# Layer 1's left and right weight splits moved to another unit, with the first bias put between the masks

### What does this kernel compute?

```python
for l in range(2):
    m_left  = einsum('bsh,oh->bso', h, W_left[l])
    m_right = einsum('bsh,oh->bso', h, W_right[l])
    u_left  = einsum('bih,bjh->bij', h, m_left) / sqrt(H)
    u_right = einsum('bih,bjh->bij', h, m_right) / sqrt(H)
    u = u_left * adj_tri + u_left * diag_mask + u_right * swapaxes(adj_tri, 1, 2)
    e = exp(u) * adj
    attention = e / (sum(e, axis=2, keepdims=True) + 1e-10)
    h_lin = einsum('bsh,oh->bso', h, W_lin[l]) + b_lin[l]
    ctx = matmul(attention, h_lin)
    h = relu(layer_norm(ctx, ln_a[l], ln_b[l]))
x = layernorm(x + h)
```

### Which lines change?

ScalarE makes the high parts of layer 1's left and right weights ahead of the linear weights' instead of behind them. VectorE makes their low parts in unit 1, one behind the second bias and one behind the third, instead of at the end of unit 0. In units 1 and 2, and in the last but one, VectorE adds the first bias between the two masks instead of behind both. The counts in the waits follow: TensorE waits for the two low parts at unit 2's first two projections, and the loads of the residual and of later inputs wait for 8 low parts instead of 9.

```diff
@@ sync
-            sp.wait_ge(dve_wlo, 9)
+            sp.wait_ge(dve_wlo, 8)
@@ tensor
-                    if k == 0 and o < 2:
-                        pe.wait_ge(dve_wlo, 4 + side)
+                    if k in (0, 2) and o < 2:
+                        pe.wait_ge(dve_wlo, (9 if k else 4) + side)
@@ scalar
                 if k == 0:
+                    w_hi_parts(1, [c_sb[1][:, 0:KC, 0:H], y_out[:, 0:KC, :]])
                     for c in range(KC):
                         wlin_hi_part(1, c)
-                    w_hi_parts(1, [c_sb[1][:, 0:KC, 0:H], y_out[:, 0:KC, :]])
@@ vector
-                split_lo(5 * l + c + 1, wlin_lo[l][:, c, :], wlin_bank[l][c][:, 0:H], wlin_hi[l][:, c, :])
+                split_lo((8 if l else 1) + c, wlin_lo[l][:, c, :], wlin_bank[l][c][:, 0:H], wlin_hi[l][:, c, :])
...
-                split_lo(5 * l + 4 + side, lo, stage.rearrange("p c (m d) -> p c d m", d=KC), hi)
+                split_lo((6 if l else 4) + side, lo, stage.rearrange("p c (m d) -> p c d m", d=KC), hi)
...
                 if before:
                     masked(0)
+                if late(k) or late(k - 1):
+                    v_bias(0)
                     masked(1)
-                v_bias(0)
+                else:
+                    if before:
+                        masked(1)
+                    v_bias(0)
...
                     v_bias(1)
+                    if k == 1:
+                        w_lo_part(1, 0, c_sb[1][:, 0:KC, 0:H])
                     if final is not None:
                         residual(0, final)
                     v_bias(2)
+                    if k == 1:
+                        w_lo_part(1, 1, y_out[:, 0:KC, :])
...
                 if k == 0:
                     for c in range(KC):
                         wlin_lo_part(1, c)
-                    w_lo_part(1, 0, c_sb[1][:, 0:KC, 0:H])
-                    w_lo_part(1, 1, y_out[:, 0:KC, :])
```

### Where does the old version spend its time?

The page is one execution under the profiler, slowest core; times in us unless marked ns, Lnnn a source line. Parts: engine busy times, 40 slices in busy tenths (PEclk is TensorE's granted clock), DMA queues, the critical chain, the costliest instruction groups (busy, mean ns, idle before and its releaser), DMA issues.

```text
span 851.1 us, 13375 instructions
## 1 busy us (share of the span) xinstructions
PE 821.1 (96%) x4492; PEld 743.7 (87%) x4492; DVE 689.4 (81%) x1375; ACT 476.1 (56%) x853; POOL 396.4 (47%) x407
## 2 busy tenths in 40 slices
PE   8899999999999999999999999999999999999990
PEld 8888999888999988999988899988899898899880
DVE  5647688879888788888879888788888879889777
ACT  5445464756547475564746547475564657556633
POOL 2333364354544445364345545445464444536334
PEclk9999999999999999999999999999999999999996
DMA  8800401504233141422403242150422404151101
GB/s 235 205 13 13 87 14 36 138 9 81 87 76 98 22 99 55 87 87 47 128 13 75 87 87 88 31 121 24 87 87 60 115 16 110 36 124 38 38 1 74
DMA packets 126435, 62.35 MB, mean 73 GB/s; under 512 B 98976, under 2 KB 126112, under 8 KB 126368
## 3 DMA queue, kind: packets, MB, share of 16 engines
q1 hardware_dynamic: 126368, 61.50, 28.6%
HBM read 37.88 MB, written 12.58 MB: 59 GB/s over the span
## 4 chain that ended last, share of the span: by engine, by line
PE 79%; DVE 11%; issue 4%; ACT 4%; POOL 0%; POOLq 0%; ACTq 0%; DVEq 0%
PE ps_n L387 12%; PE ps_n L385 12%; PE ps_n L386 12%; PE ps_v L385 7%; PE ps_v L387 7%; PE ps_v L386 7%; PE ps_u L385 5%; PE ps_u L387 4%; PE ps_u L386 4%; DVE n_lo L834 3%; PE ps_c L387 2%; PE ps_c L386 2%; PE ps_c L385 2%; ACT y_out L623 2%; DVE hT_lo L938 2%
## 5 line engine op out<-in xcount | busy, mean ns | idle before, releaser
L1169 POOL TENSOR_TENSOR v_lo<-vb,v_hi 128x384 fp32r<-128x384 f32 x128 | 133.6, 1044 | 159.8 <-ACT v_hi L594 159.8
L834 DVE TENSOR_TENSOR n_lo<-ps_n,n_hi 128x512 fp32r<-128x512 f32 x192 | 131.9, 687 | 78.8 <-ACT n_hi L608 78.7
L608 ACT ACTIVATE n_hi<-ps_n 128x512 fp32r<-128x512 f32 x192 | 114.1, 594 | 141.4 <-PE ps_n L387 141.3
L385 PE MATMUL ps_v<-wlinT_hi,hT_hi 128*128 128x384 f32 x384 | 130.1, 339 | 3.9 <-DVE vb L828 3.8
L387 PE MATMUL ps_v<-wlinT_hi,hT_lo 128*128 128x384 f32 x384 | 129.4, 337 | 0.0
L386 PE MATMUL ps_v<-wlinT_lo,hT_hi 128*128 128x384 f32 x384 | 129.2, 336 | 0.0
L1181 POOL TENSOR_TENSOR std<-mv,half 128x4 f32<-128x4 f32 x32 | 39.1, 1222 | 192.9 <-DVE mv L849 192.9
L594 ACT ACTIVATE v_hi<-vb 128x384 fp32r<-128x384 f32 x128 | 66.7, 522 | 90.7 <-DVE vb L828 90.7
L385 PE MATMUL ps_u<-n_hi,hT_hi 128*128 128x256 f32 x384 | 110.2, 287 | 4.3 <-DVE n_lo L834 4.3
L385 PE MATMUL ps_n<-hT_hi,wL_hi 128*128 128x512 f32 x288 | 112.9, 392 | 0.3 <-DVE wL_lo L792 0.3
L387 PE MATMUL ps_n<-hT_hi,wL_lo 128*128 128x512 f32 x288 | 113.1, 393 | 0.0
(11 more groups left out here) (119 smaller groups left out, 1868.0 us busy)
## 6 DMA issues: line engine op xcount, KB each, us to landing
x_in<-in_x_dram SPq DMA_DIRECT2D x60, 192.0 KB, 3.8
out_dram<-y_out SPq DMA_DIRECT2D x15, 768.0 KB, 6.3
x_res<-in_x_dram SPq DMA_DIRECT2D x14, 768.0 KB, 5.6
h_full<-c_sb SPq DMA_DIRECT2D x224, 48.0 KB, 2.0
adjT<-in_adj_dram SPq DMA_DIRECT2D x64, 64.0 KB, 3.6
adj_in<-in_adj_dram SPq DMA_DIRECT2D x16, 256.0 KB, 2.8
x_in<-in_x_dram SPq DMA_DIRECT2D x3, 768.0 KB, 4.8
c_sb<-in_L_gnn_W_left_dram SPq DMA_DIRECT2D x2, 576.0 KB, 6.6
```

The lines of the kernel that those rows point to most:

```text
L385: nc.tensor.matmul(dst, s_hi, m_hi, start=first, stop=False)
L608: nc.scalar.activation(n_hi[:, ch, :, side, :], ps_n[o % 3][:, :].rearrange("p (q i) -> p q i", q=G), ACT.Copy).then_inc(act_nhi, 1)
L834: nc.vector.tensor_tensor(n_lo[:, ch, :, side, :], ps_n[o % 3][:, :].rearrange("p (q i) -> p q i", q=G), n_hi[:, ch, :, side, :].bitcast(F32),
L1169: nc.gpsimd.tensor_tensor(v_lo[n % 2][:, q, 0:H], vb[:, q % 2, :], v_hi[n % 2][:, q, 0:H].bitcast(F32), ALU.subtract)\
```

### What were the times without the change?

| What | Value |
|---|---|
| median of 3 runs (lowest to highest) | 852.93 us (851.04 to 853.35) |
| profiled execution, its span | 852.78 us, 851.1 us |
| TensorE (PE) busy | 821.1 us, 96% |
| VectorE (DVE), ScalarE (ACT), GpSimd (POOL) busy | 81%, 56%, 47% |
| PE waits for `vb`, whole run | 3.8 us in 3 waits, longest 2.9 us |
| PE waits for `n_lo`, whole run | 4.3 us in 14 waits, longest 0.5 us |
| granted PE clock, 38 to 40, 40 to 42, 44 to 46 us | 1.00, 0.53, 1.00 |
| ACT idle before the first `wlinT_hi` of layer 1 (30.57 us) | 2.77 us |

### What was predicted before the run?

The prediction took TensorE, busy 96% of the span, to bound the kernel. It summed 3.0 us of wait, 1.5 of half clock and 0.9 in unit 2 to 5.4 us, less 0.3, giving 847.8 us, range 846.0 to 850.3.

### Did it help?

About level: a run takes 0.47% less time than it did.

The changed kernel takes 848.92 us (median of 6 runs, 848.71 to 849.89), the kernel before 852.54 us in the same comparison (6 runs, 850.99 to 853.35). The medians lie 3.6 us apart; the ratio is 0.9953 with a 95% interval of 0.9942 to 0.9964, by which the change is worth about 4.0 us (3.1 to 4.9). The profiled executions took 852.78 us before (span 851.1) and 849.89 us after (span 848.2).

A forecast was written before the change was run, and what follows sets the result against it.

The forecast's parts named there:

- 3.0 us of wait: Head of unit 1: TensorE's wait for the first bias, 3.0 us, should go.
- The clock's share: Unit 1, behind the wait: values(2) at half clock takes 3.03 us against 1.56; gain taken as 1.5 us.
- Unit 2: Head of unit 2: the bias between the masks removes the idle 0.7 us, with some start-up 0.9 us.
- the two low parts and one mask: Head of unit 1: the change takes these from ahead of VectorE's first bias, so TensorE's 3.0 us wait should go.
- waits that reappear: Later units: they run at TensorE's pace, nearly all the gain should reach the end; 0.3 us taken off.
- The feared stall beside GpSimd: Unit 1: low parts delay first context product some 3 us, nearly cancelling the gain; chances 0.11 within 0.3%, 0.03 slower.

### Why was the prediction right, and what it left out?

The forecast was 847.8 us, 846.0 to 850.3, a gain of 5.1 us; the change measures 848.92 us, with a ratio of 0.9953 that makes the gain 4.0 us. Stretches of two traces are compared here between marks that stand once in every unit: unit 1's first value product on TensorE, and GpSimd's `std` row.

- **The main cause: layer 1's two low parts stood on VectorE ahead of the first bias of unit 1, and TensorE stood still for that bias, 2.86 us.** With the low parts alone moved (and ScalarE's order with them), the stretch from unit 1's first value product to its `std` falls from 23.43 to 18.70 us, by 4.73 us, and the kernel takes 848.28 us. The prediction had 3.0 us of wait and 1.5 us of clock there, 4.5 us.
- **The clock's share was right.** It was claimed that the third value product, values(2), ran at half clock because of the wait ahead of it. With the bias between the masks and the low parts left in place, the wait was 1.34 instead of 2.86 us, the granted clock stayed at 1.00 (2.4 GHz) instead of 0.53 in the 2 us from 40 to 42 us, and unit 1 gained 3.07 us for 1.52 us less of waiting. So 1.55 us were the clock's; the prediction took 1.5.
- **Unit 2 was right.** The bias between the masks was to bring 0.9 us; every kernel that has it there gains 0.96 to 1.02 us from one `std` to the next (25.20 to 25.23 us against 26.19 to 26.22 in those without it).
- **In unit 1 the prediction took the two low parts and one mask from ahead of the bias together, without giving each its share.** The mask's share is nothing once the low parts are gone: the stretch measures 18.71 us with the bias between the masks and 18.70 us with it behind both.
- **The step that failed: "Later units run at TensorE's pace, so nearly all should reach the end; I take off 0.3 us for waits that reappear."** The term was mis-sized, 1.65 us and not 0.3, and the prediction named no place for it. In the last but one unit, unit 30, where the diff also puts the bias between the masks, the new order makes VectorE stand 1.50 us for a value product, and the time from the `std` of unit 29 to that of unit 30 rises from 27.02 to 28.67 us. The order put there alone in the kernel before costs the same (28.64 us, ratio 1.0021); with the order taken out of the changed kernel there, the unit takes 27.07 us again, and the kernel 847.03 us; with the wait filled by two steps of VectorE the unit takes 27.04 us under the new order. So it is the standing still that costs. The rows of unit 30 were there to be read: no wait of TensorE for the first bias, so nothing to win, and a VectorE without a gap for 6.50 us. The unit did run at TensorE's pace before (the chain of work that ended last stays on TensorE from 772.94 us to beyond 799 us); it was the edit that made another chain, through VectorE, ScalarE and GpSimd, the longer one.
- **How 1.50 us on VectorE become 1.65 us of the unit.** VectorE's second bias comes 1.54 us later within the unit (8.04 against 6.50 us from its first mask). ScalarE and then GpSimd split that value, so GpSimd stands 2.05 us instead of 0.51 us ahead of its low part, and its first scaled and shifted `c_sb` ends 1.6 us later within the unit. VectorE, by then only 0.9 us behind, must wait for that `c_sb` (1.44 instead of 0.86 us), and the statistics and the `std` come behind it. TensorE first loses 0.46 us at the fourth value product (4.50 us ahead of the kernel before at the projection ahead of it, 4.04 us at that product) and 0.11 us within it. It loses another 1.07 us at the transposes, where the last normalised graph is not ready: from the first transpose to the scores behind them take 2.53 us instead of 1.46. Together that is 1.64 us.
- **The feared stall beside GpSimd did not come, but not by much.** The prediction's way to no gain was that the moved low parts, beside GpSimd's work, hold up the first context product by some 3 us. GpSimd's two steps beside the low parts took 2.15 us each instead of 0.73, its first low part of the exponents ended at 41.44 us, and the first context product, which needs it, began at 41.84 us, without a wait.

The Trainium skill, PSUM — Partial Sum Buffer, section "Engine vs sequencer instructions", says that VectorE's queue is strictly first in, first out. The trace agrees: in unit 30 TensorE makes the second mask's scores ahead of the value product, yet VectorE, whose next instruction was the bias on that product, stood 1.50 us before it took up the bias and then the mask.

### What carries over to other kernels?

To move an instruction earlier on an engine that works in program order puts its wait ahead of all that followed it: read in every stage that the edit touches whether the operand is there by then, and how much slack the chain that runs on from that engine has, also where another engine sets the stage's pace. One edit applied to three stages can win in one, bring nothing in the second and lose in the third, and a mark that stands once in every stage, compared between two traces, shows each of them where the total shows only the sum. Work whose result is needed two stages later belongs behind what the next engine waits for.

### What did the runs show that was not expected?

- A wait of TensorE can cost well over its length, and a shorter one far less over. The 2.86 us wait was followed by the lower of the two clock levels (1.2 GHz) up to the first projection, and unit 1 took 4.72 us longer than without a wait (23.43 against 18.71 us). After the 1.34 us wait the clock stayed up, and unit 1 took 1.65 us longer (20.36 us).
- GpSimd's rows stretch beside VectorE operations that read two tensors of SBUF. In the changed kernel, beside the low parts `wL_lo` (38.86 to 40.86 us) and `wR_lo` (41.25 to 42.98 us):

```profile
39.29 2.15 POOL L1169 TENSOR_TENSOR e_lo<-ex,e_hi 128x256 fp32r<-128x256 f32 x1
41.41 2.15 POOL L1163 TENSOR_TENSOR ex<-ex,adjT 128x256 f32<-128x256 f32 x1
...
44.35 0.73 POOL L1169 TENSOR_TENSOR e_lo<-ex,e_hi 128x256 fp32r<-128x256 f32 x1
```

  Both long rows end 0.58 us behind the end of VectorE's operation, and the same `e_lo` step takes 0.73 us when no such operation of VectorE runs beside it (44.35 us). The Trainium skill, SBUF — State Buffer, section "SBUF: two separate sides", says that the two engines share one pair of ports, that a VectorE operation with two SBUF inputs takes it for the whole instruction against a GpSimd operation that reads SBUF, and that the other blocks meanwhile; the rows agree, though spans on GpSimd are rough.
- Unit 1 started between 33.77 and 35.06 us in seven profiled executions, though the order of every engine is the same up to 27.5 us. The spread is there from the first transposes on: they began at 5.59 us both in the changed kernel's execution and in the one with the order in units 1 and 2 only, but the value products of unit 0 began at 9.68 us in the first and at 8.75 us in the second. Four transposes took 0.85 us from start to start in the first and 0.45 us in the second (from 6.08 us on), which is about the ratio of the two clock levels. In the traces' records of the granted clock the first entry, at the upper level (2.4 GHz), begins between 5.65 us (the earliest start) and 7.62 us (the latest), and the seven executions stand in the same order by that entry, by the first value product and by the start of unit 1. So TensorE's first rise to the upper level, while it does transposes, looks like the cause; that was read from the traces and not tried. The spread is as large as some of the effects told here, and is why distances between marks were compared rather than single spans.
